# A fused decoder layer on eight cores: three of the first six transfers issued by ScalarE instead of SyncE

**Profiler page.** One profiled execution on the slowest core, in us unless ns is written; L12 is line 12 of the kernel. 1 busy time (PEld: TensorE's weight loads), 2 busy tenths in 40 slices (PEclk: granted clock), 3 DMA queues, 4 the chain that ended last, 5 costly groups with the idle time before them and its releaser, 6 DMA issues.

```text
span 573.4 us, 8959 instructions; the slowest of 8 cores (568.5 to 573.4 us)
## 1 busy us (share of the span) xinstructions
PE 558.9 (97%) x3053; PEld 480.8 (84%) x3053; DVE 390.6 (68%) x735; ACT 330.4 (58%) x641; POOL 315.4 (55%) x230
## 2 busy tenths in 40 slices
PE   8999998999999999999999999999999999989996
PEld 5888886887899899888988998999899889869855
DVE  3427645979956763866387568666777978973786
ACT  4524354565645565466456966765586467856630
POOL 2457695571554684368356836664676467675000
PEclk9999998999999999999999999999999999999999
DMA  7956355564364555636558656775666775355201
GB/s 198 239 168 169 102 148 148 183 188 142 92 203 147 153 157 184 187 110 196 178 159 278 185 184 187 246 225 156 199 216 221 229 230 150 113 180 202 57 0 38
DMA packets 50301, 96.74 MB, mean 169 GB/s; under 512 B 5712, under 2 KB 6352, under 8 KB 49744
## 3 DMA queue, kind: packets, MB, share of 16 engines
q1 hardware_dynamic: 50256, 96.17, 55.7%
HBM read 95.62 MB, written 0.52 MB: 168 GB/s over the span
## 4 chain that ended last, share of the span: by engine, by line
PE 82%; DVE 9%; issue 2%; DMA 2%; POOL 2%; ACT 2%; SPq 0%; DVEq 0%; ACTq 0%
PE bank L1016 19%; PE bank L1018 19%; PE bank L1017 18%; PE bank L1216 9%; PE bank L1169 4%; PE bank L1069 3%; PE bank L1205 2%; PE bank L1186 2%; DMA w_raw<-weights 2%; PE bank L1278 2%; POOL w_lo L565 1%; PE bank L1073 1%; DVE wf_lo L920 1%; DVE probs L866 1%; DVE probs L855 1%
## 5 line engine op out<-in xcount | busy, mean ns | idle before, releaser
L565 POOL TENSOR_TENSOR w_lo<-w_raw,w_hi 128x512 fp32r<-128x512 f32 x179 | 242.0, 1366 | 188.9 <-ACT w_hi L598 187.4
L598 ACT ACTIVATE w_hi<-w_raw 128x512 fp32r<-128x512 f32 (+1 forms) x245 | 149.2, 625 | 72.0 <-PE bank L1018 49.3
L828 DVE TENSOR_TENSOR w_lo<-w_raw,w_hi 128x512 fp32r<-128x512 f32 (+1 forms) x66 | 58.9, 912 | 36.8 <-ACT w_hi L598 36.8
L1016 PE MATMUL bank<-pT_hi,xr_hi 128*128 128x512 f32 (+2 forms) x192 | 67.3, 350 | 0.0
L1018 PE MATMUL bank<-pT_hi,xr_lo 128*128 128x512 f32 (+2 forms) x192 | 65.1, 339 | 0.0
L1017 PE MATMUL bank<-pT_lo,xr_hi 128*128 128x512 f32 (+2 forms) x192 | 64.7, 337 | 0.0
L1216 PE MATMUL bank<-y,w_lv 128*128 128x128 f32 x512 | 64.4, 275 | 0.0
L1216 PEld LDWEIGHTS bank<-y,w_lv 128*128 128x128 f32 x512 | 61.9, 192 | 1.2
L662 ACT ACTIVATE y<-bank 128x512 f32<-128x512 f32 x64 | 37.1, 591 | 41.3 <-PE bank L1205 41.3
L571 POOL TENSOR_TENSOR lk_lo<-turned,lk_hi 128x512 fp32r<-128x512 f32 x32 | 45.0, 1410 | 25.2 <-ACT lk_hi L611 25.2
L866 DVE TENSOR_SCALAR probs<-probs,row_inv 128x512 f32<-128x512 f32 (+1 forms) x64 | 53.5, 835 | 2.3
(11 more groups left out here) (192 smaller groups left out, 1293.4 us busy)
## 6 DMA issues: line engine op xcount, KB each, us to landing
w_raw<-weights SPq DMA_DIRECT2D x243, 256.0 KB, 3.1
w_lv<-lv_weights SPq DMA_DIRECT2D x64, 256.0 KB, 3.9
w_raw<-xs SPq DMA_DIRECT2D x16, 256.0 KB, 4.3
ctx_sb<-ctx_rows SPq DMA_DIRECT2D x4, 1024.0 KB, 8.3
wf_sb<-ffn_weights SPq DMA_DIRECT2D x8, 512.0 KB, 5.5
xr_last<-x_last SPq DMA_DIRECT2D x1, 512.0 KB, 4.5
x_own<-x_rows SPq DMA_DIRECT2D x1, 512.0 KB, 5.1
out<-y_sb SPq DMA_DIRECT2D x2, 256.0 KB, 2.2
```

Of the source, the lines that this page charges most:

```text
L565: nc.gpsimd.tensor_tensor(w_lo[:, s], w_raw[:, n % RAW], w_hi[:, s].bitcast(F32), ALU.subtract).then_inc(lo_pool, 1)
L598: nc.scalar.activation(dest[:, 0:w], w_raw[:, n % RAW, 0:w], ACT.Copy).then_inc(hi_done, 1)
L828: nc.vector.tensor_tensor(lo[:, 0:w], w_raw[:, n % RAW, 0:w], hi[:, 0:w].bitcast(F32), ALU.subtract).then_inc(lo_vector, 1)
L1016: nc.tensor.matmul(dst, still[0], move[0], start=start, stop=False)
```

**Timings so far.**

| what | before |
|---|---|
| the two timed runs, us | 571.96 and 591.22, median 581.59 |
| the profiled execution, us | 575.2 |
| its span, slowest core (core 6), us | 573.4 |
| spans of all cores, us | 568.5 (core 7) to 573.4 (core 6) |
| TensorE busy, share of the span | 97% |
| mean granted TensorE clock, core 6 | 0.996 |
| chain that ended last: PE, DVE, DMA | 82%, 9%, 2% |

**Computes.**

```python
q, k, v = x @ w_q, x @ w_k, x @ w_v             # 32 query heads, 8 key heads of 128
lk, lv  = (x @ w_lq) @ w_lk, x @ w_lv           # latent keys and values, 32 heads
q, k, lk = rope(q), rope(k), rope(lk)
x = layernorm(x + attn(q, k, v) @ w_o + attn(q, lk, lv) @ w_lo)
x = layernorm(x + fake_quant(x) @ fake_quant(ctx))
x = layernorm(x + (clip(x * sx) @ clip(weight * sw)) / (sx * sw))
```

**Change tried.** SyncE issues items 0, 2 and 4 ahead of its list. ScalarE issues items 1, 3 and 5 (lq0, x1 and k1) ahead of its own, before its first `split`. The same bytes go to the same slots and count up the same semaphores; all later transfers stay with SyncE.

```diff
@@ block.sync
-            for n in range(RAW):
+            for n in range(0, RAW, 2):
                 load(n)
@@ block.scalar
+            for n in range(1, RAW, 2):
+                source = xs[X_NO[ITEMS[n]]] if ITEMS[n][0] == "x" else weights[CHUNK_NO[ITEMS[n]]]
+                nc.scalar.dma_start(w_raw[:, n, 0:width(ITEMS[n])], source[:, 0:width(ITEMS[n])]).then_inc(raw_in[n], 16)
             for name, *a in SCHEDULE:
                 if name == "split":
                     split(a[0])
```

**Forecast.** The prediction took core 6's end to be set by k0's arrival, then TensorE without gaps. From 575.2 us, at most 0.4 us gained on k0 and about as much lost to sharing gave 574.5 us, range 570 to 583 us.

**After the run.** Change in run time: +0.4%.

The kernel became slower by 0.4%: over the executions in which no core was held back, the ratio of after to before is 1.004, 95% interval 1.0023 to 1.0057. Those executions took 571.49 to 572.89 us before and 573.62 to 575.25 us after. In the others (5 of 10 before, 7 of 11 after, all at 590 us or more) at least two cores ran at a mean granted clock of about 0.95 or less and ended 15 us or more later, which later executions show with either kernel and which moves the plain medians to 581.55 and 591.53 us; all comparisons here leave such cores out.

A forecast was written before the change was run, and what follows sets the result against it.

The forecast's parts named there:

- Where the change acts, and that the head reaches the end one for one: First microseconds only; on core 6 TensorE then runs without gaps, so head gains or losses reach the end nearly one for one.
- ScalarE issues its three ahead of its table load, and the load costs nothing: At ScalarE's start: three issues first, then the 1.28 us table load ends at about 3.4 us, before x0 lands at 3.6 to 3.8.
- k0 is issued 0.4 us earlier and gains that: SyncE's list without lq0, at about 0.43 us per issue: k0 issued some 0.4 us earlier, gaining 0.4 us at most.
- Sharing costs 0.3 to 0.5 us on x0: Same DMA engines, lq0 beside x0 and x1 beside k0: x0 and k0 may land 0.3 to 0.5 us later.
- 0.4 us gained, as much lost: Sum for the head: at most 0.4 us gained on k0, about as much lost to sharing, so 0 with 1 us uncertainty.
- TensorE's clock falls only if the table load goes first, and then for three steps: Slower case: lq0 issued at 2.0 us, TensorE idles, three half-clock steps each 4.08 us longer, 588 us; slower by over 2%: 0.03.
- The base of 575.2 us: Time of the kernel before in its profiled execution, from which the forecast expected no change or a little less.
- The range of 570 to 583 us: Forecast range for the whole kernel around 574.5 us, with 0.95 chance of staying within 2%.

**Why the prediction was wrong.**

The main cause of the slowdown is that two queues now move data side by side while x0, the first thing that every engine needs, is under way. With one queue x0 is served ahead of the rest and took 2.5 to 3.3 us from issue to landing. With lq0 in ScalarE's queue beside it, x0 took 3.1 to 3.2 us on one core of each pair (cores 0 and 1, 2 and 3, 4 and 5, 6 and 7) and 5.2 to 5.8 us on the other, the late one. With lq0 alone moved to ScalarE the loss is all there: 574.66 and 574.91 us, and the second core of a pair ended at a median of 572.0 us, against 569.8 us in the kernel before run beside it. With x1 and k1 alone on ScalarE's queue from the start it was 575.64 to 576.05 us; with the same two put there only after x0 and lq0 had landed the loss is all gone: 571.63 to 572.71 us, ratio to the kernel before 0.9997 (0.9984 to 1.001).

- **Where the change acts, and that the head reaches the end one for one**: right. From the second lq step to the end it is 558.3 to 558.9 us on 15 of 16 cores of the two profiles.
- **ScalarE issues its three ahead of its table load, and the load costs nothing**: right. The load ended at 3.43 us, ahead of x0's landing on all cores.
- **k0 is issued 0.4 us earlier and gains that**: the issue moved, from 1.6 to 1.19 us, but the transfer grew longer, on core 0 from 5.05 to 5.34 us and on core 2 from 4.84 to 5.91 us. The k product started on core 0 at 7.41 us before and 7.23 us after, on core 2 at 7.20 and 7.80 us. That x1 in the other queue is what lengthened it fits, but no run shows it by itself.
- **Sharing costs 0.3 to 0.5 us on x0**: this is the step that failed. The size was not worked out from any row, and it was one size for every core. It is about right for one core of each pair (3.1 to 3.2 us from issue to landing, 0 to 0.7 us more than before); the other one needed 5.2 to 5.8 us, 2.2 to 3.0 us more than the same cores before. The metric is the slowest core, so the sum "0.4 us gained, as much lost" had its loss too small by some 2 us.
- **TensorE's clock falls only if the table load goes first, and then for three steps**: partly. The table load did not go first, and TensorE did run at half rate: from its first matmuls on, and on a late core through most of the first step, not for three steps. That step took 6.00 us on a late core and 5.13 us on its partner, and 4.12 us with TensorE kept busy until it began. The forecast had set 4.08 us for each step at half rate; the price here was 0.9 us between the two cores and 1.9 us against full rate. In the kernel before, two of the eight cores had paid it as well (6.45 and 6.51 us).
- **The base of 575.2 us**: too high. Its core 6 had a single late transfer at 82.75 us (6.66 us), after which TensorE waited 2.7 us and its granted clock read 0.50 and 0.77 over two stretches of 2 us; that core needed 562.1 us from its second step to the end, all others 558.3 to 558.9 us, so the chain was not free of gaps as the forecast took it to be. The other executions at full clock took 571.49 to 572.89 us, and later ones 571.51 to 573.17 us. The forecast of 574.5 us was meant as a standstill from that base, and lies among the slower kernel's times (573.62 to 575.25 us) by chance. From 572 us, an estimate with the measured terms gives 572 + 2.84 - 0.8 = 574 us: the 2.84 us by which core 4 began its second step after its partner, less the 0.8 us by which a pair's second core ended after the first already before.
- **The range of 570 to 583 us**: too narrow. Seven of 11 executions after took 590.98 us or more, and the median, 591.53 us, is one of them. The forecast had seen such a time, 591.22 us, and left it out of its range. Five of 10 executions before took over 590 us as well, later seven of seven and six of 13; with x1 and k1 alone moved it was one of five. So nothing here shows that the change made such times more frequent.

What was argued and not shown: why one core of a pair falls behind by 2 us when two queues run, and not both by half of it. Part of it is there with one queue: in the first 3.5 us of the kernel before, one core of each pair moved 0.34 to 0.37 MB and the other 0.40 to 0.45 MB, but the first 0.26 MB of it was x0. Which of the two falls behind changes from profile to profile (cores 1, 3, 4, 6 in the changed kernel; 0, 2, 4, 7 with lq0 alone moved; 0, 3, 4, 7 with x1 and k1 alone; 0, 3, 5, 7 with 20 zero matmuls), and so does the core that ends last from one execution of the changed kernel to the next (1, 3, 5, 7 in the one of 574.62 us; 0, 2, 4, 7 in that of 573.62 us), so it isn't a property of the core. The Trainium skill's page "HBM Reference", section "Specifications (TRN2)", says that the two cores of a pair share one HBM domain and its bandwidth; it agrees with the late cores coming one to a pair, 16 of 16 pairs in four kernels, but no run here took one core of a pair away.

**What to carry to other kernels.**

Moving a transfer to a second queue saves its issue time, here 0.4 us, but takes away the order in which one queue serves its items. If one item gates everything, as x0 does here, keep the second queue empty until it has landed, and start that queue behind its semaphore. Read such a change core by core and for the worst core of each pair: a single profile of the slowest core has too much else in it to show 2 us.

**What the runs showed of the hardware that was not expected.**

- With two queues busy from the start, one core of each pair got its first 256 KB in 3.0 to 3.4 us and the other in 4.7 to 6.1 us, in four kernels and 16 of 16 pairs. With one queue, SyncE's or ScalarE's, no core needed more than 3.3 us.
- After an idle stretch from 4.4 to 7.5 us TensorE ran at half rate for 3 us on a late core, and a later wait of 2.7 us, on core 6 of the kernel before, was followed by 0.50 from 92 to 94 us. The windows of core 6 of the changed kernel (window, us; then busy us and instructions of PE, PEld, DVE, ACT, POOL; granted clock, DMA share, GB/s) show it at 0.50, the lower level of 1.2 GHz, and back at 1.00:

```profile
7.50:8.00 0.50, 0.48 (x1) 0.48 (x2) 0.50 (x2) 0.29 (x1) 0.00 (x0) 0.50 1.18 254
8.00:10.50 2.50, 2.50 (x7) 1.92 (x7) 1.51 (x3) 1.48 (x4) 0.00 (x0) 0.50 0.61 196
10.50:11.00 0.50, 0.50 (x3) 0.36 (x3) 0.46 (x1) 0.50 (x2) 0.00 (x0) 0.78 1.29 254
11.00:13.00 2.00, 2.00 (x10) 1.62 (x9) 0.23 (x1) 0.67 (x2) 1.30 (x1) 1.00 0.88 220
```

  The Trainium skill's page "TensorE: Matmul & The Clock Gate", section "What's actually happening", says that TensorE's default state is the throttled one and that activity releases it; the half rate of the zero matmuls at the start and of the products after the wait, and its absence from the products with 20 matmuls ahead, agree.
- The granted clock is not recorded everywhere. The same view of core 3 reads 1.00 for each microsecond from 7 to 10, where its pairs of matmuls took 0.85 us in the chain and later ones 0.45 us, and on core 4 it reads 1.00 from 1.2 to 4.2 us, where the zero matmuls ran at half rate, their weights loaded 0.43 us apart. The lengths of the matmuls are the surer sign.
